# Two-sweep graph layer on one core: four adjacency blocks move from the first sweep to the second

## The diff under test

It lowers two constants. With MOST_KNOWN at 12, quad 12 is no longer among the known quads of slabs 13, 14 and 15. With the last entry of KEEP_UNTIL at 7, slab 7 no longer keeps its block two above the diagonal, (7, 9). These four blocks are then only added in the first sweep, and stand in the second sweep's list: 144 products instead of 148, 112 blocks instead of 108. The order of the loads within slabs 7, 13, 14 and 15 and the slots of the loads from slab 7 on are computed from these lists.

```diff
-KEEP_UNTIL = (12, 11, 8)
-MOST_KNOWN = 13
+KEEP_UNTIL = (12, 11, 7)
+MOST_KNOWN = 12
```

## What the kernel has to compute

```python
h = relu(layernorm(x))                       # x: 8192 x 128, adj: 8192 x 8192, float32
d = 1 / sqrt(adj.sum(-1))
z = leaky_relu(d[:, None] * (adj @ (d[:, None] * h)) @ W1 + b1, 0.1)
d2 = max(sq[:, None] + sq[None, :] - 2 * z @ z.T, 0)     # sq = (z * z).sum(-1)
S = exp(-sqrt(d2 + 1e-10) / 2), kept at the 4 largest of each row, 0 elsewhere
A2 = S + adj
e = 1 / sqrt(A2.sum(-1))
out = x + e[:, None] * (A2 @ (e[:, None] * h)) @ W2 + b2
```

## Where the time went without the edit

| | |
|---|---|
| Time, median of 3 runs | 2933.49 us (2927.38 to 2939.66) |
| Profiled execution, time / span | 2925.95 us / 2924.1 us |
| PE busy | 2660.3 us, 91% |
| DVE busy | 2252.3 us, 77% |
| ACT busy | 1291.6 us, 44% |
| POOL busy | 1099.2 us, 38% |
| HBM read / written | 683.80 MB / 33.55 MB |
| granted TensorE clock, mean | 0.962 |

### One profiled run, no edit

How to read it: one execution, slowest core, us unless ns; L and a number is a source line. 1 busy time by engine, 2 the same in 40 slices (tenths; PEclk the granted TensorE clock), 3 DMA queues, 4 the chain that set the end, 5 groups by cost and what they waited for, 6 DMA issues and landing times. The chain is left out here.

```text
span 2924.1 us, 25916 instructions
## 1 busy us (share of the span) xinstructions
PE 2660.3 (91%) x9906; PEld 1673.9 (57%) x9906; DVE 2252.3 (77%) x1080; ACT 1291.6 (44%) x1509; POOL 1099.2 (38%) x678
## 2 busy tenths in 40 slices
PE   2266789999999998988999999999999999899997
PEld 1133334444477776655777777777777777644443
DVE  7787887888798998899888788877878789722233
ACT  1111000000067775545666666766667676512122
POOL 0000000000000010002666666777766666667774
PEclk8688889999999999999999999999999999999999
DMA  9778898999788887001445555555544545799994
GB/s 379 294 277 344 349 385 346 385 386 369 294 347 344 330 324 257 7 1 36 163 166 172 162 158 161 166 175 163 174 156 153 178 154 159 241 348 395 397 396 144
DMA packets 154155, 719.06 MB, mean 246 GB/s; under 512 B 16561, under 2 KB 55730, under 8 KB 74674
## 3 DMA queue, kind: packets, MB, share of 16 engines
q1 hardware_dynamic: 99314, 659.73, 59.5%
q0 software_dynamic: 17408, 33.57, 5.1%
q10 hardware_dynamic: 37312, 24.12, 2.7%
HBM read 683.80 MB, written 33.55 MB: 245 GB/s over the span
## 5 line engine op out<-in xcount | busy, mean ns | idle before, releaser
L580 POOL TENSOR_TENSOR ring_lo<-ring,a_hi 128x1024 fp32r<-128x1024 f32 x320 | 769.5, 2435 | 598.7 <-ACT a_hi L781 598.7
L805 ACT ACTIVATE row<-psum,nsq_col 128x1536 f32<-128x1536 f32 (+1 forms) x384 | 536.2, 1399 | 475.4 <-PE psum L1252 440.6
L1069 DVE MAX8 v_all<-row 128x8 f32<-128x8192 f32 x64 | 556.2, 8691 | 207.7 <-ACT row L805 207.7
L1074 DVE FIND_INDEX8 i_all<-v_all,row 128x8 uint32<-128x8192 f32 x64 | 555.8, 8685 | 0.0
L1245 PE MATMUL psum<-z_hi 128*128 128x512 f32 x1024 | 429.3, 419 | 25.9 <-ACT row L805 24.1
L561 POOL TENSOR_TENSOR diag<-ident,deg 128x512 f32<-128x512 f32 x16 | 30.5, 1906 | 1104.8 <-PE psum L1224 1011.5
L1246 PE MATMUL psum<-z_lo,z_hi 128*128 128x512 f32 x1024 | 405.6, 396 | 0.0
L781 ACT ACTIVATE a_hi<-ring 128x1024 fp32r<-128x1024 f32 x320 | 319.9, 1048 | 6.8 <-PE psum L1277 6.4
L934 DVE TENSOR_TENSOR acc<-acc,ring 128x2048 f32<-128x2048 f32 x114 | 261.9, 2297 | 71.2 <-DMA ring<-at_blocks 66.6
L1249 PE MATMUL psum<-z_hi,z_lo 128*128 128x512 f32 x1024 | 298.2, 393 | 0.0
L1158 PE MATMUL psum<-kept_low,hw 128*128 128x512 f32 x512 | 235.2, 608 | 63.4 <-DVE hw L910 55.9
(11 more groups left out here) (135 smaller groups left out, 3130.3 us busy)
## 6 DMA issues: line engine op xcount, KB each, us to landing
ring<-at_blocks SPq DMA_DIRECT2D x429, 1024.0 KB, 5.1
kept_low<-at_blocks SPq DMA_DIRECT2D x98, 1024.0 KB, 8.2
ring_more<-at_blocks SPq DMA_DIRECT2D x64, 1024.0 KB, 19.4
kept_high<-at_blocks SPq DMA_DIRECT2D x29, 1024.0 KB, 9.2
partials<-part_out POOLq DMA_DIRECT2D x64, 256.0 KB, 4.7
hw_table<-hw_out ACTq DMA_DIRECT2D x4, 1024.0 KB, 7.0
partials<-part_out SPq DMA_DIRECT2D x16, 256.0 KB, 5.5
gat<-x ACTq DMA_DIRECT2D x16, 256.0 KB, 30.4
```

The lines of the kernel that those rows point to most:

```text
L580: nc.gpsimd.tensor_tensor(ring_lo[:, k % RING, here], block[:, here], high3(k, hf).bitcast(f32), ALU.subtract).then_inc(pool_lo_made, 1)
L805: nc.scalar.activation(rows[t % 2][:, start * SLAB:(start + size) * SLAB], bank(GROUP_BANKS * (n % 2), size), ACT.Identity, scale=2.0, bia ...
L1069: nc.vector.max(v_all[:, t, :], rows[t % 2][:, :]).then_inc(max_found, 1)
L1074: nc.vector.max_index(i_all[:, t, :], v_all[:, t, :], rows[t % 2][:, :]).then_inc(row_free, 1)
```

## Timing with the edit

Faster: a run takes 0.64% less time than it did.

The changed kernel takes 2915.78 us (median of 5 runs, 2913.10 to 2918.06) where the kernel before took 2933.49 us: a ratio of 0.9936, 95% interval 0.992 to 0.9952, so 14 to 23 us less. Forecast were 2935 us, between 2922 and 2947.

What follows compares the result with a forecast made beforehand. The prediction took TensorE to set the first sweep's pace, with loads binding slabs 13 to 15, and the second sweep to be close to its limits everywhere. Its terms, -10 + 11.5 = +1.5 us, gave about 2935 us, between 2922 and 2947.

Steps and rivals of the forecast that it cites:

- the gain of the first sweep: First sweep with four products fewer: 10 us off the time, between 6 and 13.
- a cap: Slabs 13 to 15 of the first sweep: loads need 44.5 us a slab at 377 GB/s, TensorE with 12 products 41.2.
- That TensorE paces the late first sweep: From 570 to 802 us TensorE has no idle time; a product takes 3.43 us, four fewer save 13.7.
- That the loads would take part of it back: First sweep: the same 256 loads remain, with about 18 us of DMA slack, so not all 13.7 us come off.
- That a shorter first sweep leaves the second as it is but for the added blocks: Second sweep: only its four more blocks were counted, at 11.5 us; later stages do not change.
- That the new slots might let loads run ahead around slabs 7 to 12: Also into the second sweep: the full 13.7 us and some 12 us of load waits go, about 2918 us.
- strongest way to the other side: Clearly faster, about 2918 us, by loads running ahead in the new slots; chance of over 0.5% faster 0.08.
- The price of the four blocks: Second sweep: four more blocks at 2.72 us of TensorE, 10.9, taken as 11.5 us with small losses, between 10.9 and 13.
- the sum -10 + 11.5: Whole kernel: first sweep's gain and second sweep's cost give +1.5 us, about 2935 us.
- The second term: Second sweep: four more blocks cost 11.5 us, between 10.9 and 13.
- the price of a product: First sweep: one product takes TensorE 3.43 us, from the start of one to the start of the next.
- The first term: First sweep: 10 us gained, between 6 and 13, with slabs 13 to 15 bound by their loads.

## Review

### Why the prediction was wrong

**The main cause.** The kernel became 17.7 us faster because the first sweep's change gave back more than twice what the four added blocks of the second sweep cost: 29.7 us (2945.46 us with the old first sweep and 112 blocks, 2915.78 with the new one) against 13.2. By far the most of it, 24 us, goes with TensorE's work: with four products left out and the loads exactly as before the kernel went from 2945.46 to 2921.38 us, and with the new loads and four products put back it went from 2915.78 to 2939.66. TensorE's own time for the four products is 13.7 of the 24; how the other 10 come about is only in part known.

**The step that failed** is the gain of the first sweep, put at 10 us (6 to 13) where it was 29.7. It was too small in three places. The loads were taken for a cap, which was not there (3.7 us). The second sweep was to change by its four added blocks alone, but about 10 us more come with the products that are gone, and 7 of them show in its other slabs. And the new slots were put at nothing in the sum, where they are worth 5.7. The next paragraphs take these one by one.

**That TensorE paces the late first sweep, and a product costs it 3.43 us, four of them 13.7.** Right. A slab of 13 products took 45.53 us, one of 12 takes 42.09, and TensorE had no gap from 570 us up to the end in either kernel.

**That the loads would take part of it back.** Wrong. The prediction read 98% busy DMA engines at 377 GB/s as a ceiling and got a floor of 44.5 us a slab. After the change the engines moved 391 GB/s at a share of 0.96 from 570 to 700 us, 421 GB/s from 650 to 693, and the slab took 42.09 us. With the old loads and four products less they moved 404 GB/s from 711 to 754 us, where the kernel before moved 368. The share says that transfers were under way, not that no more would pass; what had held the rate was loads waiting for TensorE to free their slots (44.7 us of waits of the load queue in 50, from 670 to 720 us). The trace of before could have told it: from 420 to 430 us it moved 424 GB/s. So the three products of slabs 13 to 15 came off in full, 10.3 us; the fourth, of slab 7, gave 3.4 us in the pair of traces with the new loads and 1.6 in the one with the old, where two traces of one and the same first sweep differ by as much. The Trainium skill warns of this in "Perfetto Trace Analysis", section "Identifying the Most-Contended Engine": with 16 DMA engines occupancy is misleading, and it goes by HBM utilization. In "DMA: Bandwidth & Descriptors", section "Bandwidth", the Trainium skill has 425 GB/s for a load of 16 MB with the pair's other core idle; the 421 and 424 GB/s here agree.

**That a shorter first sweep leaves the second as it is but for the added blocks.** It does not seem to. With only the known quads cut to 12, slabs 1 to 6 of the second sweep took 172.7 us; with the old first sweep and the same second one, 179.3. The three kernels that made 12 products in slabs 13 to 15 show 171.9 to 173.3 us there (the changed one 173.3), and the five that made 13 show 175.4 to 180.4 (the one before 176.7). That is 3.4 us in the pair of traces of before and after and 6.6 to 7.4 in the pairs of experiments, and brings 13.7 up to about 21 of the 24 us; the remaining 3 are within what the medians can tell. In these slabs TensorE is idle for 2.9 to 6.4 us in the five and 0.9 to 2.0 in the three, which accounts for most of the difference, not all. It is one trace of each kernel, and not two clean paces: in the kernel before with TensorE kept at work through three of its waits, which has 13 products, slabs 1 to 4 ran as fast as with 12 (125.8 us against 125.7 with the four products left out), and only slabs 5 and 6 were slow (51.1 us against 46.2). Why the same second sweep runs faster or slower was not found. In these traces it follows the first sweep's products and not its loads: the fast one came with the old load plan and fewer products and left with the new plan and the old number.

**That the new slots might let loads run ahead around slabs 7 to 12.** The prediction kept this for its strongest way to the other side, with 2918 us. It happened: 396 and 397 GB/s from 429 to 520 us where the kernel before had 354 and 351, fewer waits of TensorE, and a granted clock of 1.00 and 0.96 in place of 0.92 and 0.89. But it is worth only 5.6 to 5.8 us, which the two pairs of kernels with equal work show, and not always with the better clock: with the new slots and four products put back the clock was 0.92 and the loads moved 365 and 378 GB/s. So 2918 came near the measured 2915.8 by luck: it counted some 12 us for the loads' waits and nothing for the 10 us beyond TensorE's own time. What part of the 5.7 the clock has is open: the kernel before with TensorE kept at work through three of its waits held 0.96 and 1.00 and took 2928.35 us where before took 2931.4 in the same comparison, ratio 0.9982 (0.997 to 0.9995).

**The price of the four blocks, 11.5 us (10.9 to 13).** Nearly right: 13.2 us by medians, with an interval of 8 to 18. The slabs that got them (7, 13, 14 and 15) took 52.1 us before and 65.1 after, 13 more.

So the sum -10 + 11.5 should have read about -30 + 13. The second term and the price of a product were sound. The first term was held down by a cap that was none, and lacked some 6 us from the slots and 10 that come with the fewer products, of which 7 are seen in the second sweep and no cause is known.

### What to carry to other kernels

A DMA busy share near 1 beside an engine without a gap is no second limit: before capping a gain by it, look for the highest rate that any stretch of the same trace shows, and ask whether loads are waiting for buffers. Where two sweeps trade work and buffers, cut the change in two by experiment, work without plan and plan without work; here the obvious suspect, the freed slot with its fewer waits and better clock, carried 6 us, and the plain work with what follows from it 24. And where a time is to be explained to a few microseconds, compare medians: the profiled execution of the kernel before lay 7.5 us under its median.

### What was not expected of the hardware

- The 16 DMA engines showed shares of 0.96 to 1.01 at anything from 368 to 424 GB/s.
- In the kernel before, TensorE's row sums took 1.87 us after 5.46 us without work; in the changed one they took 1.05 after 2.29 us. Before, the window from 430 to 440 us had a granted clock of 0.68, that is, mostly at 1.2 of 2.4 GHz. The Trainium skill tells of matmuls at half clock after a wait for DMA ("TensorE: Matmul & The Clock Gate", section "HAM oscillation — how this bites in real kernels"); the trace agrees, with a wait for VectorE in its place. Keeping the clock up by fillers brought only 3 to 5 us.
- The same six slabs of a stage in which TensorE, VectorE and the loads all need about the same time (2.72 us a block for TensorE) took from 171.9 to 180.4 us in eight traces, one of each kernel. The three shortest are those with fewer products in the slabs just ahead; the cause is open.
